# First routing of a two-layer model: when and how the expert weights are split, and who makes the inverse map's factors

## The chip, the core and the metric

The kernel runs on one core of a Trainium2 chip. Its engines work side by side, each through its own queue in order: TensorE (PE; its weight loads are shown apart as PEld), VectorE (DVE), ScalarE (ACT), GpSimd (POOL) and SyncE (SP), which here only issues DMAs. The metric is the device time of one execution in microseconds (us).

## The reference

4,096 tokens of 128 numbers go through two layers, each attention and then a mixture of experts. What matters here is the first mixture:

```python
scores = softmax(xf @ gate_w.T + gate_b)            # N = 4096 tokens, E = 8 experts
top_w, top_idx = top_k(scores, 2); top_w /= top_w.sum()
comb = zeros(N, E).at[arange(N), top_idx].add(top_w)
for e in range(8):
    h = silu((xf @ gp_w[e].T + gp_b[e]) * (xf @ up_w[e].T + up_b[e]))   # F = 408 hidden
    y += comb[:, e] * (h @ down_w[e].T + down_b[e])
```

with xf the layer norm of the tokens. All is f32. The kernel computes only each token's two chosen experts, and gets its precision from bf16 pairs, a high half and a low half that is the rest.

## The kernel before

The program is a row of stages with a barrier of all engines between them: `front` (the first attention), `route0` (norm, scores, choice of experts, and where each token goes), `experts0` (the first mixture), `attend1`, `route1` and `experts1`. There is no scheduler: each engine's instructions stand in the order in which they are written, and wait on semaphores. The change is in `route0`, with its helper `Scores`, and in the loop of GpSimd in `experts0`.

**Scores.** The 32 tiles of 128 tokens go in 8 groups of four. VectorE normalizes a group, TensorE transposes it (L838), ScalarE copies that (L857) and makes the high half of the rows (L858), GpSimd makes the low half (L796), and TensorE multiplies with the gate's weights (L846), one group behind its transposes. SP writes the rows of a group to DRAM when the low half is there (L958).

**Choice and slots.** From all scores VectorE finds both experts of each token and marks them in `chosen` (L1050). TensorE counts them with two products (L988, L989), `counted`. From the counts VectorE works out a slot for each of the 8,192 pairs of token and choice; slots are grouped by expert, in 39 tiles of 256 (78 blocks of 128).

**Inverse map.** The experts need the way back: which token sits in a slot. For choice k, VectorE compares each slot's block number with 78 blocks (`one_hi`, L1084: 2,496 columns) and its place within a block with 128 places (`one_lo`, L1086: 4,096 columns). Two factors follow, side by side in `named[k]`: the token's row in its tile (ScalarE, L1020) and its tile's number times 128 (GpSimd, L975). 32 products a choice of `one_lo` with `named` (L995) add up the token numbers of all slots; VectorE reads them into `source` (L1095 to L1098). `named` borrows the memory of the weights `WU` and `WG`, `one_lo` and `one_hi` that of the second layer's weights.

**Weights.** The 24 weights (for each of 8 experts up, gate and down) come over SP's queue into two sets of buffers; expert e's load waits until expert e-2 is turned (L962 to L967). After the map TensorE turns each by four transposes into one of four PSUM banks (L1006, L1009), ScalarE copies the high half (L1025), and VectorE subtracts it for the low half (L1102).

**Gathers.** When `source` is ready and all rows are written, GpSimd fetches the rows of the first 8 slot tiles (`AHEAD`), two indirect DMAs a tile (L897). In `experts0` it goes on with tile q when tile q-8 has been transposed, and beside it splits the second layer's weights. TensorE there takes the tiles in turn (L1217 transposes, L1230 and L1242 products).

## Time and profile before

| | us |
|---|---|
| median of 3 runs | 907.24 (905.81 to 907.42) |
| profiled execution, whole | 909.6 |
| its span (what the profile's clock covers) | 907.6 |
| busy: PE, DVE, ACT, POOL | 654.7, 644.1, 515.8, 379.4 |
| mean granted clock of TensorE | 0.828 of 2.4 GHz |

Times in the rows are us from the span's start. The stage `route0` starts at about 240 and the first product of `experts0` at 356.0; the last instruction ends at 907.6. A row of a timeline merges neighbouring instructions of one line; the bracket behind it is the idle time before it and the engine or line that ended it. Ends of matmuls are modelled and overlap the next start by some 0.2 us, so the pace is read from start to start. The granted clock is 0.50 at 1.2 GHz and 1.00 at 2.4 GHz; a number between them is a mean over a stretch with both.

### The profile page before, as it was taken

What the parts mean: (1) busy time and instruction counts of PE and PEld (TensorE: products, weight loads), DVE (VectorE), ACT (ScalarE), POOL (GpSimd) and SP (SyncE); (2) the same over time, 40 slices, a digit from 0 to 9 for tenths busy, and PEclk for the clock granted to TensorE, in tenths of its full rate; (3) what the DMA queues carried; (4) which work ended last, traced back from release to release, by engine and by line L of the source; (5) the groups of instructions that cost most, each with busy time, mean ns of one, the idle gap of its engine ahead of it and who ended that gap; (6) DMA issues with size and microseconds to landing.
All of it is one profiled execution on the core that took longest, in us unless ns stands there. A gap on an engine that the chain in (4) does not pass through costs nothing. (4 is left out here: it accounts for less than half of the span.)

```text
span 907.6 us, 24666 instructions
## 1 busy us (share of the span) xinstructions
PE 654.7 (72%) x7977; PEld 557.1 (61%) x7978; DVE 644.1 (71%) x1754; ACT 515.8 (57%) x1009; POOL 379.4 (42%) x429
## 2 busy tenths in 40 slices
PE   5789999999470535869958995166676333999887
PEld 3459998999370435869958994144455311577665
DVE  7957777777669823858856884356668479699977
ACT  4657777667331223858856884044452179788853
POOL 6345555555453453747756500777706100000000
PEclk9889999999655555989988998579995555899989
DMA  7897879880230063223322411122200030000002
GB/s 210 94 124 109 115 111 109 108 104 0 56 93 0 6 162 98 77 60 85 87 69 63 58 37 50 50 67 70 67 0 1 1 99 0 1 0 0 0 25 69
DMA packets 78419, 57.55 MB, mean 63 GB/s; under 512 B 13824, under 2 KB 73632, under 8 KB 78208
## 3 DMA queue, kind: packets, MB, share of 16 engines
q1 hardware_dynamic: 71360, 42.65, 25.9%
q0 software_dynamic: 5824, 13.51, 6.2%
q8 instruction: 46, 0.75, 0.4%
q10 hardware_dynamic: 1152, 0.33, 0.2%
q14 instruction: 37, 0.30, 0.1%
HBM read 26.10 MB, written 9.39 MB: 39 GB/s over the span
## 5 line engine op out<-in xcount | busy, mean ns | idle before, releaser
L897 POOL DMA_INDIRECT part_xs<-rows_dram,part_source x78 | 80.8, 1036 | 63.3 <-PE experts_xt_ps L1217 39.4
L401 POOL TENSOR_TENSOR front_split<-front_probs,front_split 128x512 bf16<-128x512 f32 x64 | 72.9, 1160 | 80.3 <-ACT front_probs L660 80.3
L1350 POOL DMA_INDIRECT attend_rows<-ys_dram,build_slot x64 | 63.9, 998 | 67.8 <-POOLq L116 49.3
L1258 ACT ACTIVATE experts_gated<-experts_g_ps,build_gb 102x256 f32<-102x256 f32 x156 | 64.9, 467 | 46.3 <-PE experts_g_ps L1230 46.0
L1291 DVE SCALAR_TENSOR_TENSOR experts_z<-experts_u_ps,build_ub,experts_gated 102x256 f32<-102x256 f32 x156 | 67.6, 477 | 17.5 <-issue 9.0
L1242 PE MATMUL experts_y_ps<-part_WD,experts_hh 102*128 x936 | 62.8, 222 | 9.5 <-issue 7.5
L1230 PE MATMUL experts_g_ps<-experts_xt,part_WG 128*102 128x256 bf16 x468 | 66.3, 279 | 1.6 <-issue 1.4
L1242 PEld LDWEIGHTS experts_y_ps<-part_WD,experts_hh 102*128 102x128 bf16 x936 | 57.0, 99 | 13.9 <-issue 11.6
L1230 PE MATMUL experts_u_ps<-experts_xt,part_WU 128*102 128x256 bf16 x468 | 65.4, 277 | 0.0
L1283 DVE TENSOR_TENSOR experts_hh<-experts_hidden,experts_hh 102x512 bf16<-102x512 f32 x78 | 58.9, 793 | 2.8 <-ACT experts_hidden L1267 2.7
L1264 ACT ACTIVATE experts_hh<-experts_z 102x512 bf16<-102x512 f32 x78 | 49.0, 628 | 10.1 <-DVE experts_z L1291 8.2
L657 ACT ACTIVATE front_split<-front_st 128x512 bf16<-128x512 f32 x64 | 38.4, 600 | 28.5 <-PE front_st L521 28.5
L1230 PEld LDWEIGHTS experts_u_ps<-experts_xt,part_WU 128*102 x468 | 53.9, 129 | 0.1
L1230 PEld LDWEIGHTS experts_g_ps<-experts_xt,part_WG 128*102 x468 | 52.3, 130 | 2.1 <-issue 2.0
L1813 DVE TENSOR_TENSOR experts_hh<-experts_hidden,experts_hh 128x512 bf16<-128x512 f32 x64 | 44.3, 692 | 11.5 <-ACT experts_hh L1760 10.8
L1706 PE MATMUL experts_banks<-experts_XG,build_W 128*128 (+1 forms) x192 | 46.7, 396 | 5.8 <-DVE experts_XG L1792 5.8
L1720 PEld LDWEIGHTS experts_banks<-build_W,experts_hh 128*128 128x128 bf16 x768 | 46.1, 99 | 6.5 <-issue 3.9
L1720 PE MATMUL experts_banks<-build_W,experts_hh 128*128 (+1 forms) x768 | 48.0, 222 | 2.3 <-DVE experts_Y L1808 2.3
L1749 ACT CAST experts_XG<-experts_banks 128x512 f32 (+1 forms) x16 | 37.5, 2624 | 19.8 <-PE experts_banks L1692 19.7
L650 ACT COPY front_scores<-front_st 128x512 f32<-128x512 f32 x64 | 37.7, 588 | 19.3 <-PE front_st L491 19.3
L1267 ACT ACTIVATE experts_hidden<-experts_z 102x512 f32<-102x512 f32 x78 | 48.1, 616 | 0.0
L491 PE MATMUL front_st<-front_Q,front_Wrel 96*128 96x32 bf16 x1024 | 46.6, 193 | 0.0
(311 smaller groups left out, 1770.7 us busy)
## 6 DMA issues: line engine op xcount, KB each, us to landing
front_K<-front_k_planes SPq DMA_DIRECT2D x96, 128.0 KB, 4.6
front_Q<-front_q_planes SPq DMA_DIRECT2D x96, 64.0 KB, 4.3
ys_dram<-experts_ys SPq DMA_DIRECT2D x39, 128.0 KB
experts_w<-in_L_ffn_w_dram POOLq DMA_DIRECT2D x16, 256.0 KB, 3.5
front_scores<-in_ctx_dram SPq DMA_DIRECT2D x8, 256.0 KB, 4.7
build_X<-in_x_dram SPq DMA_DIRECT2D x8, 256.0 KB, 5.1
rows_dram<-build_XHL SPq DMA_DIRECT2D x8, 256.0 KB, 2.3
attend_cg<-build_ctxT SPq DMA_DIRECT2D x8, 256.0 KB, 2.3
```

Source lines behind the costliest of these rows:

```text
L401: pool.tensor_tensor(by_half(split[w][:, 1, :], part), by_bank(probs[:, part, :]), by_half(split[w][:, 0, :], part), ALU.subtract).then_in ...
L897: pool.indirect_dma_start(T.xs[q % AHEAD][:, s, :], None, T.rows_dram[:, :], bass.IndirectOffsetOnAxis(ap=T.source[:, b:b + 1].bitcast(U32 ...
L1230: last = pe.matmul(ps[j][0:R0, c * ST:(c + 1) * ST], one(W[:, wh, ds(e, 1), cc * R0:(cc + 1) * R0]), xt[v][:, xh, :], start=(n == 0), stop ...
L1242: last = pe.matmul(y_ps[u][:, sub, :], hh[u][:, xh, c, sub * P:(sub + 1) * P], one(T.WD[:, wh, ds(e, 1), c * P:(c + 1) * P]), start=(c == ...
L1258: last = act.activation(gated[j][:, c * ST:(c + 1) * ST], g_ps[j][0:R0, c * ST:(c + 1) * ST], ACT.Identity, bias=one(T.gb[:, ds(e, 1), j * ...
L1264: act.activation(hh[v][:, 0, j * HC:(j + 1) * HC, :].rearrange("p c t -> p (c t)"), z[j][:, :], ACT.Silu).then_inc(high, 1)
L1267: act.activation(hidden[j][:, :], z[j][:, :], ACT.Silu).then_inc(silu_ready, 1)
L1283: dve.tensor_tensor(h[:, 1, :], hidden[j][:, :], h[:, 0, :], ALU.subtract).then_inc(low, 1)
L1291: last = dve.scalar_tensor_tensor(z[j][:, c * ST:(c + 1) * ST], u_ps[j][0:R0, c * ST:(c + 1) * ST], one(T.ub[:, ds(e, 1), j * HC + c:j * H ...
L1350: pool.indirect_dma_start(rows[g % 2][:, t, k, :], None, T.ys_dram[:, :], bass.IndirectOffsetOnAxis(ap=T.slot[:, k, g * G + t:g * G + t + ...
L1706: last = pe.matmul(bank[c][:, :], flat2(T.W1[:, wh, ds(e, 1), c * P:(c + 1) * P]), flat3(XG[xh][:, ds(e, 1), 32 * j:32 * j + 32, :]), star ...
L1720: last = pe.matmul(bank[4 + w][:, m * P:(m + 1) * P], hh[w][:, xh, c, m * P:(m + 1) * P], flat2(T.W2[:, wh, ds(ee, 1), c * P:(c + 1) * P]) ...
```

## The change

The weight split moves to a place under the routing. There are three sets of load buffers instead of two. The first six weights (`EARLY`) are turned one a step within the score loop, from its step 3; six more (up to `COUNTED`) stand on TensorE's queue ahead of the counting products, eight more (up to `NAMED`) ahead of the map's products, and the last four behind them. The turn is now a product of f32 with the identity that leaves its sum open; then, once ScalarE has copied the high half, a product of that half with minus the identity (`cut`) is added into the same bank, which leaves the low half, and ScalarE copies it too. VectorE no longer takes part. The score loops of TensorE and ScalarE are written out instead of looped. `named` has memory of its own. VectorE works out both choices' slots first and then compares; the tile factor of choice 0 is made by ScalarE in 32 small operations, that of choice 1 by VectorE. GpSimd makes neither, and gathers two tiles (`FETCHED`) in `route0` and the other six at the start of `experts0`.

```diff
+FETCHED = 2
...
-        groups(pe, step, 4, 1)
-
-    def scalar(self, act):
+        if between is None:
+            groups(pe, step, 4, 1)
+        else:
+            for s in range(GROUPS + 1):
+                step(s, s % 2)
+                between(s)
...
+        def one(g, v):
+            act.wait_ge(self.xt_done, g + 1)
+            at_least(act, self.s_done, g - 1)
+            act.copy(self.xnT[v][:, :], self.xt_ps[v][:, :]).then_inc(self.xt_copied, 1)
+            act.copy(self.T.XHL[:, ds(g * G, G), 0, :], self.ln.xn[v][:, :, :]).then_inc(self.high, 1)
...
+        else:
+            for g in range(GROUPS):
+                one(g, g % 2)
+                between(g)
...
+STAGED = 3
+EARLY, COUNTED, NAMED = 6, 12, 20
...
-        named = [W[:, :, :, :].rearrange("p a e f -> p (a e f)")[:, 0:TILES * 2 * BLOCKS]
-                 .rearrange("p (t h c) -> p t h c", t=TILES, h=2) for W in (T.WU, T.WG)]
+        named = [a.sb(f"named{k}", [P, TILES, 2, BLOCKS], BF16) for k in range(TOPK)]
+        minus = a.sb("minus", [P, P], BF16)
...
-            e, bank = n // 3, ring[n % 4]
+            e, bank = n // 3, ring[2 + n % 2 if n < EARLY else n % 4]
...
-                    at_least(sp, w_turned, 3 * (e - 1))
+
+                def load(e):
+                    v = e % STAGED
+                    at_least(sp, w_turned, 3 * (e - STAGED + 1))
...
+                for e in range(STAGED):
+                    load(e)
+                for g in range(GROUPS):
+                    sp.wait_ge(sc.low, g + 1)
+                    sp.dma_start(rows[:, g * G:(g + 1) * G, :],
+                                 T.XHL[:, g * G:(g + 1) * G, :, :].rearrange("p t a d -> p t (a d)")).then_inc(rows_out, 16)
+                    if g == 6:
+                        load(3)
+                for e in range(4, E):
+                    load(e)
...
-                for k in range(TOPK):
-                    pool.wait_ge(hi_ready, k + 1)
-                    pool.tensor_tensor(named[k][:, :, 1, :], one_hi[:, k, :, :], spread(blocks[:, 0:TILES], BLOCKS), ALU.mult)\
-                        .then_inc(tile_named, 1)
-
                 pool.wait_ge(rows_out, 16 * GROUPS)
                 pool.wait_ge(source_ready, 1)
-                for q in range(AHEAD):
+                for q in range(FETCHED):
...
+                def turn(n):
+                    e = n // 3
+                    v = e % STAGED
+                    pe.wait_ge(w_in[v], 48 * (e // STAGED + 1))
...
+                    for c in range(C0):
+                        if n % 3 == 2:
+                            out, src, eye = weights(n, 0)[1][:, c * P:(c + 1) * P], down[v][:, c * R0:(c + 1) * R0], P
+                        else:
+                            out, src, eye = weights(n, 0)[1][:, c * R0:(c + 1) * R0], (up, gp)[n % 3][v][:, c, :], R0
+                        last = pe.matmul(out, src, T.identF[0:eye, 0:eye], start=(c == 0), stop=False, skip_group_check=True)
+                    last.then_inc(w_turned, 1)
+
+                def cut(n):
+                    pe.wait_ge(w_high, n + 1)
+                    if n == 0:
+                        pe.wait_ge(minus_set, 1)
+                    high, bank = weights(n, 0)
+                    rows = R0 if n % 3 == 2 else P
+                    pe.matmul(bank, minus[0:rows, 0:rows], high, start=False, stop=True, skip_group_check=True).then_inc(w_cut, 1)
...
+                def split(first, end):
+                    for n in range(first, end + 1):
+                        if n < end:
+                            turn(n)
+                        if n > first:
+                            cut(n - 1)
+
+                def between(s):
+                    n = s - 3
+                    if n >= 0:
+                        turn(n)
+                    if n >= 1:
+                        cut(n - 1)
+                sc.tensor(pe, between)
+                cut(EARLY - 1)
+                split(EARLY, COUNTED)
                 pe.wait_ge(chosen_ready, 1)
                 m = chosen[:, :, :].rearrange("p e t -> p (e t)")
                 pe.matmul(pre_ps[:, 0:E * TILES], T.before[:, :], m, start=True, stop=True)
                 pe.matmul(tot_ps[:, 0:E * TILES], T.ones[:, :], m, start=True, stop=True).then_inc(counted, 1)
+                split(COUNTED, NAMED)
...
-                for n in range(3 * E):
-                    e = n // 3
...
-                act.wait_ge(inverted, 1)
...
+                def low(n):
+                    act.wait_ge(w_cut, n + 1)
+                    out, src = weights(n, 1)
+                    act.copy(out, src).then_inc(w_low, 1)
+
+                def split(first, end):
+                    for n in range(first, end + 1):
+                        if n < end:
+                            high(n)
+                        if n > first:
+                            low(n - 1)
...
+                sc.scalar(act, between)
+                act.wait_ge(shifted_ready, 1)
+                act.activation(PR[:, :, :], sc.SC[:, :, :], ACT.Exp).then_inc(exp_ready, 1)
+                high(EARLY - 1)
+                low(EARLY - 2)
+                low(EARLY - 1)
+                split(EARLY, COUNTED)
+                split(COUNTED, NAMED)
...
+                rows_named(0)
+                for t in range(TILES):
+                    last = act.activation(named[0][:, t, 1, :], one_hi[:, 0, t, :], ACT.Copy, scale=float(P * t))
+                last.then_inc(tile_named[0], 1)
+                rows_named(1)
+                split(NAMED, 3 * E)
...
+                for k in range(TOPK):
                     dve.tensor_tensor(one_hi[:, k, :, :], blocks[:, :].unsqueeze(1).to_broadcast([P, TILES, BLOCKS]),
-                                      spread(base[:, cols], BLOCKS), ALU.is_equal).then_inc(hi_ready, 1)
+                                      spread(base[:, k * TILES:(k + 1) * TILES], BLOCKS), ALU.is_equal).then_inc(hi_ready, 1)
+                for k in range(TOPK):
                     dve.tensor_tensor(one_lo[:, k, :, :], T.iotaB[:, 0:P].unsqueeze(1).to_broadcast([P, TILES, P]),
-                                      spread(lo[:, cols], P), ALU.is_equal).then_inc(lo_ready, 1)
+                                      spread(lo[:, k * TILES:(k + 1) * TILES], P), ALU.is_equal).then_inc(lo_ready, 1)
+                dve.wait_ge(hi_ready, TOPK)
+                dve.tensor_tensor(named[1][:, :, 1, :], one_hi[:, 1, :, :], spread(blocks[:, 0:TILES], BLOCKS), ALU.mult)\
+                    .then_inc(tile_named[1], 1)
...
-                for n in range(3 * E):
-                    dve.wait_ge(w_high, n + 1)
-                    out, src = weights(n, 1)
-                    dve.tensor_tensor(out, src, weights(n, 0)[0], ALU.subtract).then_inc(w_low, 1)
...
-                for q in range(RING, SLOT_TILES):
-                    pool.wait_ge(xt_done, q - RING + 1)
+                for q in range(FETCHED, SLOT_TILES):
+                    at_least(pool, xt_done, q - RING + 1)
                     gather_rows(pool, T, q)
-                    if q % 4 == 0:
+                    if q >= RING and q % 4 == 0:
                         split(q // 4 - 2)
```

TensorE's queue at the end of the scores, before (`route_xt_ps` is the transposed group, `route_s_ps` the scores; names in the brackets are semaphores):

```order
L838 MATMUL route_xt_ps<-build_identF,route_ln_xn 128x128 [waits route0_xt_copied,route0_ln_xn_ready]
L838 MATMUL route_xt_ps<-build_identF,route_ln_xn 128x128 x3
L846 MATMUL route_s_ps<-build_gateT,route_xnT 128x8 [waits route0_s_ready,route0_xt_copied]
L846 MATMUL route_s_ps<-build_gateT,route_xnT 128x8 x3
L76 REGISTER_ALU
L76 COMPARE_AND_BRANCH
L846 MATMUL route_s_ps<-build_gateT,route_xnT 128x8 [waits route0_s_ready,route0_xt_copied]
L846 MATMUL route_s_ps<-build_gateT,route_xnT 128x8 x3
L988 MATMUL route_pre_ps<-route_chosen,build_before 128x256 [waits route0_chosen_ready]
L989 MATMUL route_tot_ps<-route_chosen,build_ones 128x256
```

and now:

```order
L839 MATMUL route_xt_ps<-build_identF,route_ln_xn 128x128 [waits route0_xt_copied,route0_ln_xn_ready]
L839 MATMUL route_xt_ps<-build_identF,route_ln_xn 128x128 x3
L847 MATMUL route_s_ps<-build_gateT,route_xnT 128x8 [waits route0_s_ready,route0_xt_copied]
L847 MATMUL route_s_ps<-build_gateT,route_xnT 128x8 x3
L1018 MATMUL route_ring<-build_identF,route_gp 128x102 [waits route0_w_low,route0_w_in1]
L1018 MATMUL route_ring<-build_identF,route_gp 128x102 x3
L1027 MATMUL route_ring<-part_WU,route_minus 128x408 [waits route0_w_high]
L847 MATMUL route_s_ps<-build_gateT,route_xnT 128x8 [waits route0_s_ready,route0_xt_copied]
L847 MATMUL route_s_ps<-build_gateT,route_xnT 128x8 x3
L1018 MATMUL route_ring<-build_identF,route_down 102x128 [waits route0_w_low,route0_w_in1]
L1018 MATMUL route_ring<-build_identF,route_down 102x128 x3
L1027 MATMUL route_ring<-part_WG,route_minus 128x408 [waits route0_w_high]
```

The last groups' transposes and scores now have turns (`build_identF`) and cuts (`route_minus`) between them, each turn behind a wait for its load and each cut behind ScalarE's high half.

TensorE's queue from the counting products to the first weights, before:

```order
L988 MATMUL route_pre_ps<-route_chosen,build_before 128x256 [waits route0_chosen_ready]
L989 MATMUL route_tot_ps<-route_chosen,build_ones 128x256
L995 MATMUL route_tot_ps<-part_WU,build_W 128x156 [waits route0_lo_ready,route0_tile_named,route0_row_named]
L995 MATMUL route_tot_ps<-part_WU,build_W 128x156 x31
L995 MATMUL route_tot_ps<-part_WG,build_W 128x156 [waits route0_lo_ready,route0_tile_named,route0_row_named]
L995 MATMUL route_tot_ps<-part_WG,build_W 128x156 x31
```

and now, from the last cuts ahead of the count, and around the map's products:

```order
L1027 MATMUL route_ring<-part_WD,route_minus 102x512 [waits route0_w_high]
L1047 MATMUL route_pre_ps<-route_chosen,build_before 128x256 [waits route0_chosen_ready]
L1048 MATMUL route_tot_ps<-route_chosen,build_ones 128x256
L1018 MATMUL route_xt_ps<-build_identF,route_up 128x102 [waits route0_w_low,route0_w_in1]
L1018 MATMUL route_xt_ps<-build_identF,route_up 128x102 x3
L1018 MATMUL route_xt_ps<-build_identF,route_gp 128x102 [waits route0_w_low,route0_w_in1]
...
L1027 MATMUL route_ring<-part_WG,route_minus 128x408 [waits route0_w_high]
L1055 MATMUL route_tot_ps<-route_named,build_W 128x156 [waits route0_lo_ready,route0_tile_named0,route0_row_named]
L1055 MATMUL route_tot_ps<-route_named,build_W 128x156 x31
L1055 MATMUL route_tot_ps<-route_named,build_W 128x156 [waits route0_lo_ready,route0_tile_named1,route0_row_named]
L1055 MATMUL route_tot_ps<-route_named,build_W 128x156 x31
```

The map's products stood directly behind the count, and stand now behind eight more weights.

GpSimd's queue from the last low halves to the first waits of `experts0`, before:

```order
L796 TENSOR_TENSOR build_XHL<-route_ln_xn,build_XHL 128x4x128 [waits route0_high] x2
L975 TENSOR_TENSOR part_WU<-build_W,route_blocks 128x32x78 [waits route0_hi_ready]
L975 TENSOR_TENSOR part_WG<-build_W,route_blocks 128x32x78 [waits route0_hi_ready]
L897 DMA part_xs<-rows_dram,part_source 128x256 [waits route0_source_ready,route0_rows_out]
L897 DMA part_xs<-rows_dram,part_source 128x256 x15
L949 UNCONDITIONAL_BRANCH
L1182 UNCONDITIONAL_BRANCH [waits barrier_Pool_Activation_PE_DVE_SP_gather]
L1185 DMA experts_w<-in_L_ffn_w_dram 128x512
L1186 DMA experts_w<-in_L_ffn_w_dram 128x4x128
L897 DMA part_xs<-rows_dram,part_source 128x256 [waits experts0_xt_done]
```

and now:

```order
L797 TENSOR_TENSOR build_XHL<-route_ln_xn,build_XHL 128x4x128 [waits route0_high] x2
L914 DMA part_xs<-rows_dram,part_source 128x256 [waits route0_source_ready,route0_rows_out]
L914 DMA part_xs<-rows_dram,part_source 128x256 x3
L967 UNCONDITIONAL_BRANCH
L1261 UNCONDITIONAL_BRANCH [waits barrier_Pool_Activation_PE_DVE_SP_gather]
L1264 DMA experts_w<-in_L_ffn_w_dram 128x512
L1265 DMA experts_w<-in_L_ffn_w_dram 128x4x128
L914 DMA part_xs<-rows_dram,part_source 128x256 x12
L914 DMA part_xs<-rows_dram,part_source 128x256 [waits experts0_xt_done]
```

Its two large products (L975) are gone, four gathers stand ahead of the stage's end instead of 16, and 12 behind the first load of `experts0`.

## Rows read from the trace of the kernel before

**Rows 1.** Timeline of TensorE in the scores: start us, us, engine, line, operation, count [idle before].

```profile
257.88 1.11 PE L838 MATMUL route_xt_ps<-build_identF,route_ln_xn 128*128 128x128 f32 x4 [0.27 <-DVE route_ln_xn L160]
...
260.66 1.11 PE L838 MATMUL route_xt_ps<-build_identF,route_ln_xn 128*128 128x128 f32 x4 [0.17 <-DVE route_ln_xn L160]
...
264.02 3.42 PE L846 MATMUL route_s_ps<-build_gateT,route_xnT 128*128 128x8 f32 x16
```

**Rows 2.** Stretches: us, length, busy PE, PEld, DVE, ACT, POOL, granted clock, DMA.

```profile
244.00:268.00 24.00, 21.00 (x96) 20.05 (x96) 17.31 (x94) 8.83 (x16) 17.08 (x21) 0.50 0.40 117
309.00:312.00 3.00, 3.00 (x25) 3.00 (x24) 0.96 (x4) 0.00 (x0) 0.00 (x0) 0.50 0.00 0
314.00:316.00 2.00, 2.00 (x18) 1.84 (x17) 1.34 (x3) 1.76 (x4) 1.06 (x1) 0.80 0.02 4
588.00:591.00 3.00, 3.00 (x12) 2.45 (x11) 2.93 (x13) 1.17 (x2) 2.39 (x3) 0.50 0.19 46
591.00:594.00 3.00, 2.23 (x10) 1.05 (x9) 0.47 (x6) 1.27 (x2) 2.08 (x4) 0.96 0.24 78
```

**Rows 3.** Timeline of VectorE, from the choice of experts to the last weight.

```profile
275.39 1.27 DVE L1050 TENSOR_TENSOR route_chosen<-route_one 128x256 bf16<-128x256 f32 x1
...
277.85 0.42 DVE L1059 COPY route_tot<-route_tot_ps 128x256 f32<-128x256 f32 x1
...
282.38 0.59 DVE L1077 TENSOR_TENSOR route_A<-route_one,route_csum 128x256 f32<-128x256 f32 x1
...
284.34 2.76 DVE L1084 TENSOR_TENSOR build_W<-route_blocks,route_base 128x2496 bf16<-128x2496 f32 x1
287.01 4.42 DVE L1086 TENSOR_TENSOR build_W<-build_iotaB,route_lo 128x4096 bf16<-128x4096 f32 x1
291.35 4.75 DVE L1077 TENSOR_TENSOR route_A<-route_one,route_csum 128x256 f32<-128x256 f32 x1
...
351.57 0.69 DVE L1102 TENSOR_TENSOR part_WD<-route_ring,part_WD 102x512 bf16<-102x512 f32 x1 [0.36 <-ACT part_WD L1025]
```

**Rows 4.** Timeline of GpSimd, the map and the gathers.

```profile
287.18 8.48 POOL L975 TENSOR_TENSOR part_WU<-build_W,route_blocks 128x2496 bf16<-128x2496 bf16 x1 [20.58 <-DVE build_W L1084]
...
314.94 1.20 POOL L897 DMA_INDIRECT part_xs<-rows_dram,part_source  x1 [6.16 <-DVEq L1098]
...
333.93 0.95 POOL L897 DMA_INDIRECT part_xs<-rows_dram,part_source  x1 [0.30 <-issue]
```

**Rows 5.** Timeline of TensorE from the second map products to the experts.

```profile
308.88 4.32 PE L995 MATMUL route_tot_ps<-part_WG,build_W 128*128 128x156 bf16 x32 [8.81 <-POOL part_WG L975]
...
323.21 0.94 PE L1009 MATMUL route_ring<-build_identF,route_up 102*128 102x102 f32 x4 [6.74 <-DMA route_down<-in_L_ffn_down_w_dram]
...
348.44 0.94 PE L1009 MATMUL route_xt_ps<-build_identF,route_up 102*128 102x102 f32 x4 [1.79 <-DMA route_down<-in_L_ffn_down_w_dram]
...
356.01 1.03 PE L1217 MATMUL experts_xt_ps<-build_identB,part_xs 128*128 128x128 bf16 x8 [5.09 <-issue]
...
360.81 0.39 PE L1217 MATMUL experts_xt_ps<-build_identB,part_xs 128*128 128x128 bf16 x4
```

**Rows 6.** Timeline of TensorE in the attention stage, products of f32.

```profile
588.06 1.92 PE L1378 MATMUL attend_v_ps<-build_WT,attend_cg 128*128 128x128 f32 x8
589.77 1.77 PE L1389 MATMUL attend_q_ps<-attend_xnT,build_WT 128*128 128x512 f32 x2
...
611.15 1.06 PE L1378 MATMUL attend_v_ps<-build_WT,attend_cg 128*128 128x128 f32 x8
```

**Rows 7.** Timeline of ScalarE, the row factor.

```profile
287.13 2.38 ACT L1020 ACTIVATE part_WU<-build_W,build_iotaP 128x2496 bf16<-128x2496 bf16 x1 [18.10 <-DVE build_W L1084]
```

**Rows 8.** One line of ScalarE: small copies, ns min/median/max, first and last start.

```profile
L619 ACT COPY build_gateT<-front_bank x2: 166/170/173, 31.7 to 31.8; 128x8 f32<-128x8 f32 x2
```

**Rows 9.** The gathers' line: from issue to landing.

```profile
DMA to landing us min/median/max: 2.5/3.0/7.5
```

**Rows 10.** The experts' transposes: ns min/median/max, first and last start.

```profile
L1217 PE MATMUL experts_xt_ps<-build_identB,part_xs x156: 217/218/314, 356.0 to 546.2; 128*128 128x128 bf16 x156
```

73 lines of the change are left out of this document (31 added, 42 removed).

## Prediction

> **What bounds the kernel now.** I read the timeline of each engine over the first routing and the first steps of the experts, then the stretches with the granted clock. Four things are to be seen. (1) The scores: TensorE takes 2.78 us a group (257.88 to 260.66) with only 0.17 us idle, and its last product ends at 267.44; I call that moment T [rows 1]. Its clock is 0.50 of full, 1.2 GHz, all through it, although it is busy most of the time [rows 2]. (2) From T to the finished map VectorE is the chain: the choice of experts ends at 276.66, the counts are copied at 277.85, the slots of the first choice start at 282.38, then come comparisons of 2.76 and 4.42 us; a small multiply that took 0.59 us the first time takes 4.75 us at 291.35 [rows 3], ending 0.4 us after GpSimd's first big product, 8.48 us from 287.18 [rows 4]. TensorE's last 32 map products, released by GpSimd's second one, end at 313.20 [rows 5]. I call this end P. (3) Then the weights: 24 turned and split, waited for by DMA. Expert 2's turn begins at 323.21 and expert 7's at 348.44, 5.05 us an expert [rows 5]; VectorE's last half ends at 352.26 [rows 3]. GpSimd's 16 gathers are over at 334.88 [rows 4], so they are hidden. (4) The experts' first product starts at 356.01, 3.75 us after the last weight [rows 3, 5]. So 42.8 us lie between P and the experts, set by weights that need nothing of the routing. That is what the change can take, and TensorE's idle time under (2) is where it puts it.
>
> **Part 1: weight work within the scores.** In steps 3 to 7 the new order puts five turns and four minus-identity products ahead of the last scores. The turn is no longer a transpose but a product of f32 with the identity. Nearest row: four such products (8 records) start at 588.06 and the next starts at 589.77, so 1.71 us a turn at 1.2 GHz; at 2.4 GHz the same takes 1.06 us with its tail against 1.92, so about 0.87 [rows 6]. The minus-identity product, 408 or 512 columns of bf16, is in no row. The 32 map products of 156 columns take 4.32 us [rows 5], 0.865 ns a column, so 443 columns on average cost 0.38 us at 1.2 GHz, half at 2.4; upper bound 0.5 if its weight load isn't covered, lower 0.19. Sum at 1.2 GHz: 5 x 1.71 + 4 x 0.38 = 10.1 us, less the 0.7 us that TensorE stood idle in these steps (0.17 in the one shown, some four such) = **9.4 us later**: T goes from 267.4 to 276.8. At 2.4 GHz the whole step (about 0.45 + 0.85 + 0.87 + 0.19 = 2.4 us) fits under the present 2.78: nothing is lost. These are the two ends; I take 1.2 GHz, since this loop shows it throughout [rows 2].
>
> This trace has 0.90 us for four transposes (1.11 with the tail [rows 1]) against 1.71 for four products [rows 6], 1.9 times. The Trainium skill, "TensorE: Matmul & The Clock Gate", section Terms, says that transpose mode is four times faster for FP32, which speaks harder against this edit: a turn would be 3.6 us, the delay 18.8 us, the result some 889. The row decides.
>
> ScalarE gets a high and a low half a step, about 0.5 us each, on top of two copies a group: some 2.3 us in a step of 4.7, hidden. On SP's queue expert 2's load now stands ahead of the first group's rows and expert 3's ahead of the last group's; only the gathers wait for the rows, at P.
>
> **Part 2: between T and the count.** VectorE needs T to T+9.2 for the choice (267.44 to 276.66). TensorE meanwhile does turn 5 and two cuts (T+2.8), then six more weights. At 1.2 GHz each is 1.71 + 0.38 = 2.09 us and the queue ends at T+15.3. It is an unbroken run of real products, and such a run raised the clock in the attention stage: 0.50 until 591, 0.96 after, with products since 588 [rows 2]. I let it rise near T+6: then T+11. The count products start 1.7 us late, of which VectorE feels 1.35 (it has small work until then). Bounds: 0 and 5.7 us. The loads keep up: three experts are asked for at the start, expert 3's goes out about T-7, and the rest follow the turns at 5.05 us an expert, less than three weights take at 2.09.
>
> **Part 3: the map.** VectorE has for each choice 1.96 us of small steps (282.38 to 284.34), then nothing of GpSimd's beside it: the 4.2 us of stall go. In its new order (slots of both, both blocks at 2.70, both columns at 4.34, then choice 1's tile factor on VectorE, 2,496 elements as in the comparison, 2.7) the times are, with the 1.35 us of part 2: first block T+22.95, first column T+29.95, second T+34.3, tile factor T+37.05. ScalarE's part: row factor 2.38 [rows 7], then 32 small tile factors. None is in the trace; an 8-column copy takes 0.17 us [rows 8], 70 more columns at the pace of the 2,496 (0.95 ns each) make 0.24, and if neighbours overlap by half, 0.12: so 3.8 to 7.7 us. With 3.8, choice 0 is ready at T+29.1, under the column comparison; with 7.7, at T+33.0, its product ends at T+37.4, 0.3 us late. So I cost it at nothing, hidden by VectorE. TensorE's weights 12 to 19 take 9 to 17 us from T+11.6: over by T+22 at the raised clock. Products: choice 0 T+30.0 to T+34.4, choice 1 T+37.1 to **T+41.4**. P = 276.8 + 41.4 = 318.2, against 313.2: 5.0 us later.
>
> **Part 4: after the map.** Before: 42.8 us. Now GpSimd's first gather starts 1.74 us after P (as 313.20 to 314.94), three more follow at 1.27 us a piece (314.94 to 333.93 in 15) and the last takes 0.94: P+6.5. The four weights left take 4 x 2.09 + 0.6 = 9.0 us at 1.2 GHz, 4.6 at 2.4; the clock rose soon after the map's products before (0.50 up to 312, 0.80 in 314 to 316 [rows 2]), so they end near P+6 and the gathers set the end. Hand-over 3.75 us as before. Experts start at P+10.2 = 328.4. The other 12 gathers fall under the experts: GpSimd is free some 0.8 us after the last gather, issues two loads, and has tile 2 gathered at P+11.2, 3.0 us more to land [rows 9]; TensorE asks for it 4.8 us after its start (360.81 [rows 5]), at P+15.0. I charge 0.5 us.
>
> **Sum.** 356.0 - 328.4 - 0.5 = 27.1 us gained. The profiled execution took 909.6 us (span 907.6 and 2.0 around it); 909.6 - 27.1 = 882.5; the median shown, 907.24, lies 2.4 below the profiled time, so **880**. The likeliest case's own range, with the count late by 0 to 5.7 us and starved tiles for up to 3, is 873 to 887.
>
> **Rivals.**
> A. *The clock rises within the scores.* Then T stays near 267.7, and the count and last weights are on time: 9.1 + 1.35 + about 2 for faster map products less, 868. For it: products and transposes of many columns would fill 3.0 us (0.90 + 1.71 + 0.38) of a step of 4.7, now 0.90 of 2.78. Against it: the clock stays at 0.50 over 24 us of this loop [rows 2]. The same page of the Trainium skill says in Part 4 that transposes do not bring the full clock and in Part 1 that sustained products do; the trace agrees with the first, and the second would give this 868. Chance 0.24.
> B. *1.2 GHz throughout.* Count at T+15.9, VectorE 5.7 us late; weights 12 to 19 until T+33.5; ScalarE names choice 0 only after them: rows until T+36, tiles T+39.9, products to T+48.6; then 9.1 us of weights. Start: 276.8 + 48.6 + 9.1 + 3.75 = 338.3, gain 17.7: 889.5, and 893 with the dearer tile factors. For it: map products back to back stay at 0.50 over 309 to 312 [rows 2]. Chance 0.14.
> C. *Thin prefetch.* Two tiles instead of eight are there; if each of the six others is waited for by a gather pair (2.5 us), 15 us return: 895. Against: a tile of the experts takes 4.9 us (39 from 356.0 to 546.2 [rows 10]), twice a pair. Chance 0.05.
> D. *Slower: TensorE's single file stands at the weights' DMA.* Waits for loads now stand on its queue ahead of the count and of the map, for which VectorE waits. If the three buffers gave no overlap, an expert would cost a load of 8.3 us (expert 2's, asked for about 314.9, turned 323.2) plus 6.3 of turning, 14.6; experts 3 to 6 make 58 us from T, and the map behind them and the four weights (15.1 + 12.9) put the start at 276.8 + 58.4 + 28.0 = 363.2, 7 us later than now: 914. It decides from 12.8 us an expert; two buffers show 5.05. Chance 0.03.
> E. *It doesn't do what it says*: the split still ends where it did, within 2 us. Only if the loads of experts 3 to 7 were held until the map; the order shows them ahead. Chance 0.02.
> The forecast holds 0.52.
>
> **The numbers.** Faster by over 0.2% (about what a measurement of this kernel can tell): all but D and E, 0.95; same 0.02; slower 0.03. The range takes in A and most of B: 866 to 893.
>
> **What would show it.** Right: last score product near 277, a clock of 0.50 until there and 1.00 soon after; no multiply over 1 us on VectorE; map products ending near 318; experts from 328. Turn near 1.7 us, cut 0.35 to 0.45 at 1.2 GHz. Wrong: a last score product at 268 (A), TensorE waiting for weight DMA before the count (D), ScalarE's tile factors over 8 us, or pauses of TensorE on gathered tiles after the start (C).

## The result, and the profile after the change

The changed kernel takes **881.88 us**, the median of four executions (878.45, 885.32, 887.18, 874.80); the kernel before took 907.33 beside it (905.81 to 911.21). The ratio is 0.970, 95% interval 0.963 to 0.977. The prediction said 880, range 866 to 893. The profiled execution took 878.45, span 876.5. Two slow single executions further down, 974.19 of the kernel before and 892.40 of `x_fetch1`, are left out of the ratios and medians.

The map's product end and the gathers stand at almost the same moments in both traces; what went is the 31 us behind them. TensorE, timeline in the scores (start us, us, engine, line, operation, count), to be held against [rows 1]:

```profile
254.42 1.71 PE L847 MATMUL route_s_ps<-build_gateT,route_xnT 128*128 128x8 f32 x8
255.99 2.01 PE L1018 MATMUL route_ring<-build_identF,route_up 102*128 102x102 f32 x8
257.79 1.06 PE L839 MATMUL route_xt_ps<-build_identF,route_ln_xn 128*128 128x128 f32 x4
...
262.02 0.55 PE L1027 MATMUL route_ring<-part_WU,route_minus 128*128 128x408 bf16 x1
262.36 1.06 PE L839 MATMUL route_xt_ps<-build_identF,route_ln_xn 128*128 128x128 f32 x4
...
268.96 1.12 PE L1018 MATMUL route_ring<-build_identF,route_up 102*128 102x102 f32 x8
269.91 0.38 PE L1027 MATMUL route_ring<-part_WD,route_minus 102*102 102x512 bf16 x1
...
272.51 0.95 PE L847 MATMUL route_s_ps<-build_gateT,route_xnT 128*128 128x8 f32 x8
```

A turn takes 1.80 us from start to start at first, a cut 0.34; from 268.96 on 0.95 and 0.22. So the clock rises within the scores, and T, the end of the last score product, is 273.46. The stretches say the same: 0.68 over 266 to 270 puts the rise at about 268.6, 12.6 us after the start of the first turn (us, length, busy PE, PEld, DVE, ACT, POOL, then the granted clock):

```profile
262.00:266.00 4.00, 4.00 (x21) 3.87 (x20) 1.22 (x6) 2.00 (x4) 2.37 (x3) 0.50 0.21 66
266.00:270.00 4.00, 4.00 (x26) 3.83 (x26) 1.31 (x5) 2.09 (x4) 0.80 (x1) 0.68 0.21 66
270.00:274.00 4.00, 3.88 (x35) 3.75 (x34) 0.66 (x3) 2.89 (x6) 1.52 (x2) 1.00 0.39 107
```

VectorE from the count to the map, against [rows 3]: the multiplies of L1155 take 0.60 and 0.62 us where the second one took 4.75, and the tile factor (L1169) is its last work before the map's end.

```profile
283.88 0.42 DVE L1137 COPY route_tot<-route_tot_ps 128x256 f32<-128x256 f32 x1
...
288.43 0.60 DVE L1155 TENSOR_TENSOR route_A<-route_one,route_csum 128x256 f32<-128x256 f32 x1
...
290.39 0.62 DVE L1155 TENSOR_TENSOR route_A<-route_one,route_csum 128x256 f32<-128x256 f32 x1
...
292.37 5.43 DVE L1163 TENSOR_TENSOR build_W<-route_blocks,route_base 128x2496 bf16<-128x2496 f32 x2
297.71 8.75 DVE L1166 TENSOR_TENSOR build_W<-build_iotaB,route_lo 128x4096 bf16<-128x4096 f32 x2
306.38 2.75 DVE L1169 TENSOR_TENSOR route_named<-build_W,route_blocks 128x2496 bf16<-128x2496 bf16 x1
```

ScalarE: the 32 small tile factors take 5.13 us, 0.16 each, and the last low half ends at 318.83.

```profile
295.38 2.38 ACT L1096 ACTIVATE route_named<-build_W,build_iotaP 128x2496 bf16<-128x2496 bf16 x1
297.66 5.13 ACT L1099 ACTIVATE route_named<-build_W 128x78 bf16<-128x78 bf16 x32
...
318.24 0.59 ACT L1070 CAST part_WD<-route_ring 102x512 bf16<-102x512 f32 x1
```

TensorE from the map to the experts, against [rows 5] (in brackets the idle time before and what ended it), and GpSimd, against [rows 4]:

```profile
287.64 1.14 PE L1018 MATMUL route_ring<-build_identF,route_up 102*128 102x102 f32 x8 [1.00 <-DMA route_down<-in_L_ffn_down_w_dram]
291.79 1.14 PE L1018 MATMUL route_ring<-build_identF,route_up 102*128 102x102 f32 x8 [0.71 <-DMA route_down<-in_L_ffn_down_w_dram]
302.89 3.85 PE L1055 MATMUL route_tot_ps<-route_named,build_W 128*128 128x156 bf16 x32 [7.94 <-ACT route_named L1099]
309.23 3.97 PE L1055 MATMUL route_tot_ps<-route_named,build_W 128*128 128x156 bf16 x32 [2.49 <-issue]
325.35 0.93 PE L1296 MATMUL experts_xt_ps<-build_identB,part_xs 128*128 128x128 bf16 x7 [7.15 <-issue]
```

```profile
314.94 1.20 POOL L914 DMA_INDIRECT part_xs<-rows_dram,part_source  x1 [41.60 <-DVEq L1181]
...
318.94 0.94 POOL L914 DMA_INDIRECT part_xs<-rows_dram,part_source  x1 [0.30 <-issue]
322.42 0.59 POOL L1264 DMA_DIRECT2D experts_w<-in_L_ffn_w_dram  x1 [2.53 <-POOLq L967]
```

The map ends (P) at 313.20 and the experts' first product starts 12.15 us later; it was 42.81. Between the last gather (319.88) and that product lie instructions that count as no work. L967 is the end of the stage, L1222 the reading of the tiles' expert numbers into an engine's registers (within 310 to 330 us: count, ns min/median/max, first and last start; the ending q marks an engine's sequencer, PEldq is TensorE's):

```profile
L967 POOLq DRAIN  x1: 5283/5283/5283, 316.4 to 316.4; - x1
L967 POOLq EVENT_SEMAPHORE  x2: 17/17/17, 321.7 to 321.8; - x2
L1222 PEldq TENSOR_LOAD <-build_owner x1: 1268/1268/1268, 322.0 to 322.0; - x1
L1222 PEldq FUSED_REGOPS  x7: 146/146/168, 323.3 to 325.1; - x7
```

GpSimd's drain ends at 321.7, 1.8 us after its last gather; the barrier opens at once; and TensorE's first product comes 3.6 us behind that, with 1.27 us of loading and seven register steps up to 325.3 in between.

The stages ahead of the first routing end up to 3.6 us apart from one profiled execution to another, so the steps are counted below from S, the start of the first score product (247.76 before, 249.08 after). The third column is an execution in which the clock stayed low through the scores; it comes from the run `x_between` told of below, whose code is the changed kernel's up to the map.

| us | before | after | clock low in the scores | prediction |
|---|---|---|---|---|
| S to T | 19.68 | 24.38 | 28.79 | 29.1 |
| T to P | 45.76 | 39.74 | 41.13 | 41.4 |
| P to the experts | 42.81 | 12.15 | 12.14 | 10.2 |
| S to the experts | 108.25 | 76.27 | 82.06 | 80.7 |
| experts to the span's end | 551.6 | 551.2 | 552.9 | 551.6 |

(Each prediction is its own term: 19.7 + 9.4, 41.4, 10.2. The map of the third column holds a change that saves 2.1 us, told below.)

### The profile page after: what moved, and what is told of

Its sections match the earlier page's. It is cut to its first block and busy times, and to the rows that moved or that the text cites. A ratio compares the mean times of both kernels' runs of the same rounds, so it can differ in the third digit from the quotient of the medians.

```text
span 876.5 us, 24912 instructions
## 1 busy us (share of the span) xinstructions
PE 664.1 (76%) x8097; PEld 567.0 (65%) x8098; DVE 622.9 (71%) x1732; ACT 532.0 (61%) x1065; POOL 363.2 (41%) x427
## 5 line engine op out<-in xcount | busy, mean ns | idle before, releaser
L914 POOL DMA_INDIRECT part_xs<-rows_dram,part_source x78 | 81.3, 1043 | 84.2 <-DVEq L1181 41.6
L1892 DVE TENSOR_TENSOR experts_hh<-experts_hidden,experts_hh 128x512 bf16<-128x512 f32 x64 | 44.3, 693 | 10.9 <-ACT experts_hh L1839 10.2
```

Of the source, the lines that this page charges most:

```text
L914: pool.indirect_dma_start(T.xs[q % AHEAD][:, s, :], None, T.rows_dram[:, :], bass.IndirectOffsetOnAxis(ap=T.source[:, b:b + 1].bitcast(U32 ...
```

## The experiments

Beside each stands the kernel before on the same chip. The changed kernel itself ran again in three of the sittings.

**The changed kernel again.**

> The changed kernel as it is, a second profile and more times. Its four times so far spread over 12 us (874.8 to 887.2), its profile has TensorE's clock rising near 268, within the scores, and the last score product at 273.47. Theory (clock): when the clock rises within the scores differs from run to run, and moves the end of the scores between about 269 (raised at once) and 278 (never), so the profile here shows another moment of rise, and the total moves with the last score product, us for us. Rival (elsewhere): the scores end at the same place within 1 us of 273.5 after the stage's start is subtracted, and the spread comes from another stage. Both expect 875 to 888.

877.01 us median (875.50, 876.85, 887.06, 877.16), before 910.05, ratio 0.967 [0.960, 0.975]. The profiled execution (875.5) has S to T 24.17 and the clock's rise after 264, the same course as above: the other moment of rise that the first theory asked of this profile did not come, so this run decides nothing about the spread.

> The changed kernel again, in five rounds, as the measure for the two beside it and for its scatter. Theory 'each run chooses anew when the clock rises within the scores' (0.5 until 264 to 267 in two profiles): single times spread over 8 us or more, where two variants without fp32 products in the scores spread over 2 us. Rival 'the spread is an accident of two sittings': 3 us or less.

880.40 median (875.68, 883.29, 877.50, 876.69, 886.70, 886.68), ratio 0.972 [0.968, 0.975]. The spread is 11 us: it was no accident.

> The changed kernel beside it once more. Its single times have lain at 875 to 879 us (clock 0.86 to 0.87) and at 883 to 887 us (0.84), in three sittings, with the profiled executions all among the former. Theory 'each execution falls into one of two courses of the clock': both groups show again, at least one time in each, and nothing between 880 and 882. Rival 'a steady scatter': times spread evenly.

881.56 median (880.36, 878.48, 882.76, 878.93, 887.68, 883.63), ratio 0.970 [0.967, 0.974]. Of the twenty single times of the changed kernel eleven lie at 874.8 to 880.4 and nine at 882.8 to 887.7, none between; but within each group they spread by 5 us, so the gap alone would be thin evidence, and "nothing between 880 and 882" missed by this run's own 880.36. That execution was the profiled one. It took the course of the others up to the experts (S to T 24.44, S to the experts 76.32) and then 554.2 us to its end, where the other three profiles of the changed kernel have 550.9 to 551.2. So some 3 us of the spread arise behind the change. That there is a second course within the scores is shown by the profile of `x_between`; how many of the nine long times took it is not shown.

**How many gathers stand before the end.**

```diff
-FETCHED = 2
+FETCHED = 8
```

> All 8 slot tiles gathered in the first routing as before, 16 gathers instead of 4. Theory (gathers on the path): the experts start 12 x 1.25 = 15.0 us later than in the changed kernel (84.1 us after the stage's start becomes 99), the stages after the start stay at 551 us: total +15, about 897. Rival (thin prefetch costs as much): with two tiles the experts' start is starved, so that eight tiles win back 5 us or more after the start, and the total rises by 10 or less. Rival (hidden): the hand-over and the last four weights cover the gathers, total within 2 us of the changed kernel.

894.92 us, ratio 0.984 [0.978, 0.991]. The sixteen gathers start at 315.03 and the experts at:

```profile
340.85 1.03 PE L1296 MATMUL experts_xt_ps<-build_identB,part_xs 128*128 128x128 bf16 x8 [22.55 <-issue]
```

15.5 us later than in the changed kernel; the twelve gathers more take 12 x 1.25 = 15.0. They were hidden by the weights before; with the weights gone they would be the path. About half of the gain hangs on the small edit that moves them behind the hand-over: 17.9 of 33.0 us by the medians of this sitting, 15.4 of 32.0 by S to the experts.

```diff
-FETCHED = 2
+FETCHED = 1
```

> The changed kernel with one gather in front of the stage's end instead of two. In the profile of the changed kernel the two row buffers' four gathers start at P+1.7 and end at P+6.7 (P is the end of the map), and the next stage's first product starts 5.5 us behind the last; behind ScalarE's last low half (P+5.6) it starts 6.5 us. Theory 'the end of the last gather on GpSimd sets the hand-over': two gathers fewer (1.25 us each) end 2.5 us earlier, and the next stage starts up to 2.5 us earlier, less what ScalarE's last low halves now ask for: 1 to 2.5 us gained. Rival 'TensorE's and ScalarE's last weights set it': no difference. Rival 'the gather left out is missed behind the hand-over': the first experts' products start at the same time or later, and 0 to 2 us are lost.

879.77 median of five, ratio 0.973 [0.969, 0.978], against 880.40 beside it: no difference. The mechanism is there: the last gather ends at 314.99, the experts start at 320.66, S to the experts is 73.68 us instead of 76.06, 2.4 earlier. But the rest then takes 553.2 us instead of 551.1, and TensorE's timeline has the reason: in front of the second tile it stands still for that tile's gather.

```profile
324.94 0.61 PE L1296 MATMUL experts_xt_ps<-build_identB,part_xs 128*128 128x128 bf16 x4 [3.68 <-DMA part_xs<-rows_dram,part_source]
```

The changed kernel transposes both tiles in one row of eight. So the gather left out is missed behind the hand-over, as the last rival has it, though the start itself did come earlier.

**No weight under the scores.**

```diff
-EARLY, COUNTED, NAMED = 6, 12, 20
+EARLY, COUNTED, NAMED = 0, 6, 20
-  turn(n); cut(n - 1)            # between the groups of scores, and their ScalarE copies
```

> No weights within the scores: six ahead of the count, fourteen ahead of the map's products, four behind. Theory (single file of TensorE): the scores end 27.5 us after the stage's start as before instead of 32.2, so 4.7 us earlier; the count comes 1 to 3 us late, the weights 6 to 19 take 14 x 1.05 us and wait for their loads, ScalarE gets to the factors 5 to 8 us later, the map's products end some 1 to 3 us later than in the changed kernel: total +1 to +4 us. Rival (the score loop's price is all lost): total -4 to -5 us, because everything behind the scores keeps its distance from them.

879.49 median (877.99 to 880.28), ratio 0.966 [0.962, 0.970]. T comes 19.59 us after S, as before the change, and 4.8 us earlier than in the changed kernel; but the six weights come later on ScalarE, which names choice 0 only at 297.27, so the map's two products run in one go behind ScalarE's tile factors and end at about 312.0, T+45.2, 5.5 us later from T. S to the experts is 76.92, within a microsecond of the changed kernel's 76.0 to 76.3: the weights cost nearly the same wherever they stand. What differs is the scatter: 2.3 us over four executions.

**The turn as transposes.** The minus-identity product is then not added to the turned weight, so the low halves aren't the rests of the high ones; the work is the same otherwise.

```diff
-last = pe.matmul(out, src, T.identF[0:eye, 0:eye], start=(c == 0), stop=False, ...)
+last = pe.transpose(out, src, T.identF[0:eye, 0:eye])
```

> The turn as four transposes again instead of four products of f32 with the identity; the cut stays. Theory (products cost 1.9 transposes but raise the clock): a turn takes 0.90 us at 1.2 GHz, the clock stays at 0.50 through the scores, which end 5.3 us later than in the kernel before (4.7 with products that got the clock up), the six weights ahead of the count take 1.28 us each and are in time; total within 3 us of the changed kernel, with less spread. Rival (transpose mode is much cheaper): a turn of 0.45 us, scores 3 us late, total 3 to 5 us less. Rival (the product is what costs): at the same clock everything is 0.8 us a weight cheaper, total 5 us less or more.

878.00 median (876.60 to 878.72), ratio 0.964 [0.960, 0.968]. A turn takes 0.92 us with its tail at the low clock instead of 2.01, 0.7 to 0.9 from start to start instead of 1.8, and S to T is 23.47. The clock stays at 0.50 through all scores and until about 280, with these turns in every step:

```profile
256.09 0.92 PE L1018 MATMUL route_ring<-build_identF,route_up 102*128 102x102 f32 x4
```

So the f32 products cost 0.9 to 1.1 us a turn more at the low clock, and the clock rose among them in all profiles but one. It doesn't pay for them: S to the experts is 75.06 here, 1.0 to 1.3 us less than in the changed kernel's profiles with the early rise. What the products are needed for is the low halves.

**Both tile factors on GpSimd again.**

```diff
+pool.tensor_tensor(named[k][:, :, 1, :], one_hi[:, k, :, :], spread(blocks...), ALU.mult)   # k = 0, 1
-ScalarE's 32 steps for choice 0, VectorE's tile factor for choice 1
```

> The changed kernel, but both tile factors are made by GpSimd as before the change (8.48 us each in the profile before). Theory 'the tile factors had become the bound of the second map product': the second one ends about 17 us after the first high one-hot (295.1 + 17 = 312.1 where VectorE's ended at 309.13), so the map ends 2.5 to 3.5 us later: about 881 to 884 us where the changed kernel shows 877 to 882. VectorE's comparison with the expert starts stands still again for 4 us or more, off the path. Rival 'GpSimd holds up VectorE's wide one-hots through the port that they share': the low one-hots of 4.38 us each take over 5 us and the map ends more than 5 us later, 885 us or more. Rival 'ScalarE was late': no difference or a gain, since ScalarE is rid of 5.1 us.

888.46 median (883.02 to 890.32), ratio 0.977 [0.973, 0.981]; the changed kernel did not run beside it and had 877.01 to 881.88 in its own sittings. By the profile the map ends at T+45.8 instead of T+39.7, 6 us later. GpSimd, and VectorE's first column comparison:

```profile
294.73 15.32 POOL L997 TENSOR_TENSOR route_named<-build_W,route_blocks 128x2496 bf16<-128x2496 bf16 x2 [21.85 <-DVE build_W L1164]
```

```profile
297.24 8.59 DVE L1167 TENSOR_TENSOR build_W<-build_iotaB,route_lo 128x4096 bf16<-128x4096 f32 x1
```

The comparison takes 8.59 us where it takes 4.42 alone, and both end at 314.3 instead of 306.5. The rows fit one reading: while a wide two-input operation of one of the two engines runs, the other's stands still. GpSimd's product is then some 4.2 us of work: the first waits from 294.73 until VectorE's block comparison ends at 297.3 and runs to about 301.5, VectorE's comparison takes its 4.42 after that (to 305.8), the second product runs to 310.05, and the second comparison takes 4.3 from there. The same reading explains the row of before: of the 8.48 us from 287.18, the first 4.2 are waiting for VectorE's 4.42 (to 291.35), and the last 4.2 are what the small multiply waits for [rows 3, 4]. The rival expected over 5 us a comparison, the map over 5 us later and a result of 885 or more, and stands.

**The low halves by VectorE.** Built on the kernel with no weight under the scores; VectorE subtracts, four times before the count and sixteen times between its own steps.

```diff
-pe.matmul(bank, minus[0:rows, 0:rows], high, start=False, stop=True, ...)   # and ScalarE's copy
+dve.tensor_tensor(out, src, weights(n, 0)[0], ALU.subtract)
```

> The changed kernel with no weight under the scores, and with the low halves taken by VectorE's subtraction as before the change (0.58 to 0.69 us each), four before the count and sixteen between VectorE's own steps; no product with minus identity, no ScalarE copy of the low half. To be held against the kernel with no weight under the scores (879.5 us), in which VectorE is free for the tile factor at T+35.7 and the map ends at T+45.3 (T is the end of the last score product). Theory 'VectorE sets the end of the map, so its low halves would stand on the path': twenty of them add 12 us to VectorE, its tile factor ends near T+48 and the map at T+52: 6 to 8 us longer, 886 to 888 us. Rival 'they fit into VectorE's waits': ScalarE, with 12 us less to do, lets the first map product start earlier, and the time is 880 us or less.

886.15 median (884.15 to 891.21), ratio 0.976 [0.973, 0.980], 6.7 us over the kernel it is built on. VectorE's tile factor comes at T+42.9 instead of T+32.9, and the map ends at T+54.3 instead of T+45.2. The time is as expected, but the way there is another. The tile factor ends at 312.87, and the map's products start only at 314.38, behind ScalarE's naming of choice 0:

```profile
304.44 2.00 PE L1016 MATMUL route_ring<-build_identF,route_gp 102*128 102x102 f32 x8 [1.75 <-DVE part_WU L1123]
306.87 2.38 ACT L1075 ACTIVATE route_named<-build_W,build_iotaP 128x2496 bf16<-128x2496 bf16 x1
309.15 5.13 ACT L1078 ACTIVATE route_named<-build_W 128x78 bf16<-128x78 bf16 x32
```

Each turn waits for a low half of VectorE's, ScalarE's high half for the turn, and the naming for the last high half.

**Eight weights more behind the map.**

```diff
-EARLY, COUNTED, NAMED = 6, 12, 20
+EARLY, COUNTED, NAMED = 6, 12, 12
```

> The changed kernel, but weights 12 to 19 are turned and split behind the map instead of between the count and the map. Theory 'the gain is the weights' time behind the map, hidden under VectorE's chain': the map ends within 1 us of where it did (VectorE sets it), and eight weights more stand behind it at 1.3 to 1.8 us each, with two loads of 4 us to wait for: 11 to 15 us longer, 889 to 893 us. Rival 'the hand-over waits for the gathers and other things anyway': under 5 us longer, 882 us or so. Rival 'the weights between count and map delay the map': the map ends 3 us or more earlier and gives part of it back.

883.56 median (882.81 to 893.76), ratio 0.975 [0.970, 0.981]. The changed kernel did not run beside it. Profile against profile, S to the experts is 82.70 us, 6.4 to 6.7 more; the map ends where it did. Twelve weights take 15.0 us behind the map where four take 5.6: 1.2 us a weight more, not 1.3 to 1.8, and 2.8 us of them fall under the hand-over, which now starts from ScalarE's last low half (325.96) and takes 3.70 us:

```profile
325.38 0.58 ACT L1070 CAST part_WD<-route_ring 102x512 bf16<-102x512 f32 x1
```

```profile
329.66 1.03 PE L1296 MATMUL experts_xt_ps<-build_identB,part_xs 128*128 128x128 bf16 x8 [4.32 <-issue]
```

**A version meant to beat it.** One gather before the end, the next stage's load behind its first gathers, weights 20 and 21 turned between the two map products, half of the second tile factor on ScalarE.

```diff
-FETCHED = 2
+FETCHED = 1
-load(0)
 for q in range(FETCHED, SLOT_TILES):
+    if q == 4: load(0)
+if k == 1: turn(NAMED); turn(NAMED + 1)          # TensorE, ahead of the second map product
+for t in range(TILES // 2, TILES): act.activation(named[1][:, t, 1, :], ..., scale=float(P * t))
```

> A version that may beat the changed kernel: one gather before the stage's end, the next stage's load of weights behind its first three gathers, weights 20 and 21 turned between the first and the second map product (TensorE stands still there for 2.5 us), and half of the second tile factor on ScalarE (16 small steps of 0.16 us) while VectorE does the other half (1.4 us instead of 2.75). Theory 'VectorE sets the second map product, and the hand-over then the last gather and the last weights': the map ends 1.0 to 1.4 us earlier, the weights behind it take 1.5 us less, and one gather less stands in front: the experts start 3 to 4.5 us earlier, 873 to 876 us where the changed kernel beside it shows 877 to 880. Rival 'ScalarE becomes the bound': its 16 steps end behind VectorE's half and weights 20 and 21 are late, so nothing or under 1 us is gained.

876.36 median (875.73 to 877.28 and one of 883.51), ratio 0.967 [0.964, 0.970], against 880.40 and 0.972 [0.968, 0.975] beside it. It has the lowest median of all, but the intervals overlap: it isn't shown to be faster. Its experts start 70.82 us after S, 5.2 earlier than in the changed kernel's profile beside it. The map gives 2.8 of them (T to P 36.94 for 39.73), more than the 1.0 to 1.4 expected, because the second product, directly behind the two turns, runs at a granted clock of 1.00; in the changed kernel it takes 3.97 us at 0.57, after 2.49 us in which TensorE stands idle:

```profile
307.05 2.36 PE L1058 MATMUL route_tot_ps<-route_named,build_W 128*128 128x156 bf16 x32
```

Of the gain 3.3 us are missing at the end. 1.4 of them arise in the first mixture, where the granted clock (the column behind POOL) is lower over the first three stretches of 20 us; the rest behind it, and no more than in the profile of `x_same3`, whose experts start no earlier. This version waits 0.43 us for the second tile's gather, where `x_fetch1` waits 3.68, since the load now stands behind the gathers. What part of the 1.4 us is the earlier start's isn't shown. Stretches of the changed kernel beside it, and of this version:

```profile
322.60:342.60 20.00, 17.86 (x157) 17.07 (x158) 11.44 (x25) 13.33 (x27) 16.18 (x18) 0.80 0.32 89
342.60:362.60 20.00, 12.66 (x147) 12.04 (x146) 11.15 (x24) 10.78 (x23) 17.16 (x18) 0.88 0.27 82
362.60:382.60 20.00, 19.52 (x221) 19.05 (x220) 16.25 (x34) 15.98 (x34) 16.70 (x18) 0.95 0.30 83
```

```profile
319.26:339.26 20.00, 17.90 (x153) 17.02 (x154) 10.98 (x25) 12.87 (x26) 16.04 (x18) 0.77 0.32 84
339.26:359.26 20.00, 13.09 (x151) 12.56 (x150) 11.18 (x25) 11.25 (x24) 17.40 (x20) 0.83 0.38 107
359.26:379.26 20.00, 19.97 (x220) 19.47 (x219) 15.62 (x34) 15.89 (x34) 16.71 (x18) 0.91 0.30 85
```

**The same without the changes to the gathers.**

> The changed kernel with weights 20 and 21 turned between the two map products and half of the second tile factor on ScalarE, but the gathers as in the changed kernel. In the version with one gather and the later weight load as well, the experts started 5.2 us earlier, counted from the first score product, and the rest of the run took 3.3 us longer. Theory 'the fewer gathers give their gain back behind the hand-over': here the map ends 1.2 us earlier and the experts start 1.2 us earlier, all of which is kept: 1 to 1.5 us under the changed kernel beside it, and within 1 us of the version with fewer gathers (876.4). Rival 'what was given back is the clock's, whatever starts earlier': the experts start 1.2 us earlier and 0.5 us or less is kept.

882.24 median (887.06, 877.71, 886.62, 880.20, 884.27, 877.85), ratio 0.969 [0.966, 0.973], against 881.56 beside it: no difference. Its own question stays open, for its profiled execution took 887.06 and went another way from the scores on. TensorE there:

```profile
268.83 1.72 PE L847 MATMUL route_s_ps<-build_gateT,route_xnT 128*128 128x8 f32 x8
270.40 2.01 PE L1018 MATMUL route_ring<-build_identF,route_up 102*128 102x102 f32 x8
...
277.20 1.72 PE L847 MATMUL route_s_ps<-build_gateT,route_xnT 128*128 128x8 f32 x8
...
292.52 0.27 PE L1048 MATMUL route_tot_ps<-route_chosen,build_ones 128*128 128x256 bf16 x1
```

and its stretches:

```profile
278.00:282.00 4.00, 3.67 (x16) 2.76 (x15) 2.40 (x7) 1.40 (x4) 0.00 (x0) 0.50 0.10 28
282.00:286.00 4.00, 4.00 (x19) 3.94 (x19) 3.69 (x10) 1.39 (x3) 0.00 (x0) 0.50 0.49 134
286.00:290.00 4.00, 4.00 (x24) 3.91 (x24) 3.11 (x8) 2.20 (x6) 0.00 (x0) 0.65 0.18 52
290.00:294.00 4.00, 3.50 (x30) 3.02 (x30) 1.14 (x3) 3.14 (x7) 0.00 (x0) 1.00 0.54 148
```

The clock stays at 1.2 GHz until about 288.8 (0.65 over 286 to 290), some 32 us after the first turn. With the same instructions TensorE's last score product ends 28.79 us after S instead of 24.38, and the count, with weights 6 to 11 ahead of it at the low clock, comes at T+13.6 instead of T+9.9; VectorE waits 3.40 us for it. S to the experts is 82.06, 5.8 more than after the change, though from the count's copy to P this version needs 27.22 us where the changed kernel needs 29.32, 2.1 less. An estimate for the changed kernel in this course is thus 84.2, 7.9 us over its other one. The instructions up to the map are the same, so the changed kernel can be expected to have both courses, and its long times fit; none of its own four profiles shows the late one.

## Why the prediction was right, and where it wasn't

The main claim, that 43 us of weights behind the map shrink to some 10 and that little comes back in front, is right. Step by step:

- **Part 1, T 9.4 us later at the low clock.** Right in the executions where the clock stays low (28.79 - 19.68 = 9.1). In all four profiles of the changed kernel the clock rises some 12 us after the first turn, and T comes 4.7 us later. That is rival A's condition, held less likely at 0.24. Rival A was mis-sized in turn: it let the clock rise at once and T stay where it was, so its 868 was 7 us low or more. What spoke against it was a row of a loop without f32 turns [rows 2]; `x_transpose` repeats that loop's clock with transposes in the turns' place, and nine of ten profiles with the products have the rise within the scores. The turn is 1.80 us (1.71 said), the cut 0.34 to 0.43 (0.38 said).
- **Part 2, the count 1.35 us late.** Nothing when the clock is up (count copied at T+10.4, as before), 3.5 us when it isn't (292.83 is T+13.9), since the rise came at T+9.9 and not at T+6. Both within the stated bounds of 0 and 5.7. TensorE does wait for weight DMA, 1.00 and 0.71 us, behind the count, where it costs nothing.
- **Part 3, T to P 41.4.** 39.74; without the 1.35 us of part 2 the prediction is 40.05. The stall went, ScalarE's tile factors took 5.13 us (3.8 to 7.7 said) and are hidden, and VectorE's own factor sets the second product (309.13, T+35.7 against T+35.7 said without part 2). Why the stall had been there was not in the prediction; the rows of `x_pooltiles` give it, and show that the old place of the tile factors would now cost 6 us and not only the 4.2 of the stall.
- **Part 4, P to the experts 10.2.** This step failed: 12.15. The gathers ended at P+6.7 (6.5 said) and the weights at P+5.6 (6 said), but the hand-over was taken from [rows 3, 5], 3.75 us behind VectorE's last instruction, and behind GpSimd's last gather it takes 5.47. `x_named12` shows 3.70 where ScalarE ends last, `x_fetch1` 5.67 where a gather does (320.66 - 314.99). The missing piece is GpSimd's drain, 1.8 us past the last gather; behind the barrier the way is 3.6 us in every profile. By the same mistake GpSimd was said to be free 0.8 us after its last gather, and issues its next load after 2.5.
- **Rivals B to E.** B's condition, a low clock throughout, came in no profile; in the late course the clock did come up at T+9.9. C did not show with two tiles gathered (551.2 us behind the start, 551.6 before, so the 0.5 us charged is lost in the scatter), and with one tile it did: 3.68 us in `x_fetch1`. The DMA waits of D were under 2 us in all.

Summed up, the forecast of 882.5 for the profiled execution stood between two groups of times, 875 to 880 and 883 to 888. For its own condition, the low clock, it said 80.7 us from S to the experts; 82.06 were measured in a version that saves 2.1 in the map, so it was an estimated 3.5 us too good: the count (2.2) and the hand-over (1.9), less 0.6 in the scores and the rest of the map. That the median of all came out 1.9 us from the forecast is in part luck.

**Open.** Why one execution raises its clock about 12 us after the first turn and another some 32, with the same instructions, isn't settled. Only one profile of the late course exists; in nine others with the same turns in the scores (the changed kernel's four, `x_fetch1`, `x_fetch8`, `x_best`, `x_pooltiles`, `x_named12`) the rise comes between 264 and 270. Two variants without f32 products in the scores spread by about 2 us over four executions each, the changed kernel by 12, which agrees. Open too is what makes the rest behind the experts' start scatter, 550.9 to 554.2 us in four profiles of one kernel.

## What to carry to other kernels

When work is moved off the path, name what it had been covering: here sixteen gathers, of which twelve, 15 us, had to be moved with it. Weigh a hand-over by the engine that will end last, not by the one that ended last before. And where TensorE is near a change of its clock, forecast both courses and how long each one's low stretch lasts; a single number between them may describe neither. Before a difference of 2 or 3 us in one stage is explained, look at how much that stage scatters between profiles of the same kernel.

## What the hardware showed beyond the forecast

- VectorE's and GpSimd's wide two-input operations ran one after the other, by the one reading that fits all their rows: 4.42 us became 8.59 beside a GpSimd product, and the GpSimd product's recorded 8.48 us hold 4.2 of waiting.
- The same instructions, two clocks: 0.50 until about 268.6 in one execution and until about 288.8 in another, 4.4 us apart at T and 8.1 at the count. Products of f32 with the identity were followed by the rise within the scores in nine profiles of ten; transposes in their place, in the one profile there is, were not.
- Work put directly ahead of a product can pay for it: the map's second product took 2.36 us behind two turns and 3.97 behind 2.49 us of idleness.
- From GpSimd's last indirect DMA to the next stage's first product it takes 5.4 to 5.9 us (5.9 in `x_fetch8`), behind ScalarE's last copy 3.7: the drain of GpSimd lies between, and 3.3 us of register work stand ahead of the first product in either case.
